# Self-attention's queries and scores issued earlier in the full steps, and the last steps reordered

## The edit

Only orders change; every instruction is kept, with its operands.

- Full steps: in part 2 `project_queries(first)` (TensorE) and its copies `keep_queries(first)` (ScalarE) are issued ahead of the output projection, the turned weights and the next keys. In part 3 `self_scores(first)` is issued after the keys and ahead of `output` and `values`.
- The two steps of `TAIL`: on TensorE the third expert product goes ahead of `attend`, and the last `output` ahead of the self-attention's values. On ScalarE the copies of the queries go behind two output copies and a pair of turned weights.
- The last stretch: on TensorE the experts of END-2 go ahead of its gates, the biases of END-2 later, and `attend` and `project_out` of END each one expert product earlier. ScalarE's `keep_attended(END)` and VectorE's `add_biases(END - 2)`, `add_attended(END)` and the `combine`s of END-1 are moved to match.

```diff
--- before.py
+++ after.py
@@ -947,6 +947,8 @@
                             route(third)
                         if b == 0 and there(old):
                             turn_last(old)
+                        if b == 2 and there(first):
+                            project_queries(first)
                         if b == 2 and there(second):
                             project_out(second)
                         if b == 3 and there(second):
@@ -960,8 +962,8 @@
                             key(after_group, after, 1)
                         if k == -1 and b == 0:
                             last_products()
-                        if b == 2 and there(first):
-                            project_queries(first)
+                        if b == 3 and there(first):
+                            self_scores(first)
                         if there(old):
                             output(old, b)
                         if there(nxt) and nxt:
@@ -980,8 +982,6 @@
                             turn_first(first)
                         if b == 2 and there(first):
                             project_values(first)
-                        if b == 3 and there(first):
-                            self_scores(first)
                     if nxt == 0:
                         for b in range(G):
                             values(nxt, b)
@@ -1011,10 +1011,10 @@
                     turn(old, 3, 0)
                     turn(old, 3, 1)
                     output(old, 2)
+                    experts(third, 2)
                     attend(second)
-                    experts(third, 2)
+                    output(old, 3)
                     project_values(first)
-                    output(old, 3)
                     project_out(second)
                     turn_gates(third)
                     if there(old + 1):
@@ -1033,20 +1033,20 @@
                 attend(END - 1)
                 project_queries(END)
                 project_out(END - 1)
+                experts(END - 2, 2)
                 turn_gates(END - 2)
-                experts(END - 2, 2)
                 self_scores(END)
                 experts(END - 2, 3)
                 turn_second(END - 1)
-                gate_biases(END - 2)
                 project_values(END)
                 experts(END - 1, 0)
                 turn_probs(END)
+                gate_biases(END - 2)
                 route(END - 1)
+                attend(END)
                 experts(END - 1, 1)
-                attend(END)
+                project_out(END)
                 experts(END - 1, 2)
-                project_out(END)
                 turn_gates(END - 1)
                 experts(END - 1, 3)
                 pe.wait_ge(least_made, 1)
@@ -1264,6 +1264,8 @@
                         if b == 1 and there(second):
                             keep_attended(second)
                         rows(b, 1)
+                        if b == 2 and there(first):
+                            keep_queries(first)
                         if b == 0 and there(old):
                             keep_last(old)
                         if b == 3 and there(second):
@@ -1278,8 +1280,6 @@
                         if there(after_group):
                             keep_key(after_group, after, 0)
                             keep_key(after_group, after, 1)
-                        if b == 2 and there(first):
-                            keep_queries(first)
                         rows(b, 3, 4)
                         if there(old):
                             keep_output(old, b)
@@ -1322,18 +1322,18 @@
                     keep_first(first)
                     keep_turned(old, 2, 0)
                     keep_turned(old, 2, 1)
-                    keep_queries(first)
+                    some(exact_excess, 8, 10)
                     keep_output(old, 1)
-                    some(exact_excess, 8, 11)
                     keep_turned(old, 3, 0)
                     keep_turned(old, 3, 1)
                     keep_output(old, 2)
-                    some(exact_excess, 11, 14)
+                    keep_queries(first)
+                    some(exact_excess, 10, 13)
                     keep_attended(second)
-                    some(exact_excess, 14, 16)
+                    some(exact_excess, 13, 16)
+                    keep_output(old, 3)
                     keep_self_values(first)
                     some(weights, 0, 4)
-                    keep_output(old, 3)
                     keep_gates(third)
                     if there(last):
                         keep_turned(last, 0, 0)
@@ -1352,8 +1352,8 @@
                 exponentials(END)
                 keep_self_values(END)
                 keep_probs(END)
+                keep_attended(END)
                 route_exponentials(END - 1)
-                keep_attended(END)
                 keep_gates(END - 1)
                 keep_second(END)
                 route_exponentials(END)
@@ -1813,24 +1813,22 @@
                 subtract_largest(END)
                 combine(END - 2, 6)
                 combine(END - 2, 7)
-                add_biases(END - 2)
                 sum_probs(END)
                 invert_sums(END)
                 normalise_probs(END)
+                add_biases(END - 2)
                 logits(END - 1)
                 likeliest(END - 1)
                 for j in range(4):
                     gates(END - 1, j)
-                for e in range(4):
-                    combine(END - 1, e)
                 add_attended(END)
                 second_statistics(END)
                 second_moments(END)
-                combine(END - 1, 4)
-                combine(END - 1, 5)
+                for e in range(4):
+                    combine(END - 1, e)
                 normalise_second(END)
-                combine(END - 1, 6)
-                combine(END - 1, 7)
+                for e in range(4, 8):
+                    combine(END - 1, e)
                 add_biases(END - 1)
                 logits(END)
                 likeliest(END)
```

## The computation

```python
x = x + cross_attention(layernorm(x), ctx)       # 16 heads of 16, sparsemax over 257 context rows
x = x + self_attention(layernorm(x))             # causal over the 32 tokens of an item, 16 heads of 16
z = layernorm(x)
probs = softmax(z @ router_w.T + router_b)       # 8 experts
e = argmax(probs)
x = x + (expert_w[e] @ z + expert_b[e]) * max(probs)
```

## Where the time went without the edit

| | before |
|---|---|
| median of 3 runs | 786.29 us (783.45 to 787.88) |
| profiled execution: time / span | 787.96 us / 786.2 us |
| TensorE busy (matmul) | 717.6 us, 91% of the span |
| VectorE busy | 682.9 us, 87% |
| ScalarE busy | 597.8 us, 76% |
| GpSimd busy | 101.9 us, 13% |
| chain that ended last | PE 65%, DVE 13%, ACT 11%, SP queue 4%, issue 3% |

### Its profile

One profiled execution on the slowest core, in us unless ns is written; L12 is line 12 of the kernel. 1 busy time (PEld: TensorE's weight loads), 2 busy tenths in 40 slices (PEclk: granted clock), 3 DMA queues, 4 the chain that ended last, 5 costly groups with the idle time before them and its releaser, 6 DMA issues.

```text
span 786.2 us, 22129 instructions
## 1 busy us (share of the span) xinstructions
PE 717.6 (91%) x7323; PEld 517.9 (66%) x7323; DVE 682.9 (87%) x3015; ACT 597.8 (76%) x2014; POOL 101.9 (13%) x365
## 2 busy tenths in 40 slices
PE   5999978888999999999999999999999967988896
PEld 4676656666667777777776776767777654756652
DVE  5899999989799999999999999999999999633553
ACT  3556999888888887888889788888888867886330
POOL 1000010101112021112011111111111102110110
PEclk9999999999999999999999999999999989999998
DMA  7142072020201203020303020211200000000000
GB/s 286 37 124 62 1 249 61 11 70 14 68 16 43 49 9 79 13 76 13 78 10 80 10 76 16 66 25 18 72 11 17 13 16 14 13 12 4 8 8 18
DMA packets 72746, 36.63 MB, mean 47 GB/s; under 512 B 66153, under 2 KB 68594, under 8 KB 70450
## 3 DMA queue, kind: packets, MB, share of 16 engines
q1 hardware_dynamic: 71184, 33.96, 16.3%
q10 hardware_dynamic: 1442, 1.19, 0.5%
HBM read 25.28 MB, written 4.46 MB: 38 GB/s over the span
## 4 chain that ended last, share of the span: by engine, by line
PE 65%; DVE 13%; ACT 11%; SPq 4%; issue 3%; DMA 1%; POOL 1%; DVEq 0%; ACTq 0%; POOLq 0%
PE quad_ps L650 9%; PE expert_ps L925 9%; PE quad_ps L666 7%; PE quad_ps L763 5%; DVE junk_v L1460 5%; PE z_ps L817 4%; PE z_ps L838 3%; ACT s_sb L1168 3%; PE expert_ps L666 3%; PE o_ps L778 3%; PE quad_ps L925 3%; PE quad_ps L689 2%; PE z_ps L650 2%; PE z_ps L866 2%; PE z_ps L799 2%
## 5 line engine op out<-in xcount | busy, mean ns | idle before, releaser
L1460 DVE SCALAR_TENSOR_TENSOR junk_v<-s_sb,tau 128x257 bf16<-128x257 f32 x512 | 222.0, 483 | 1.1
L1168 ACT ACTIVATE s_sb<-s_sb,neg 128x257 f32<-128x257 f32 x256 | 133.4, 536 | 4.6 <-POOL neg L541 4.6
L1160 ACT ACTIVATE junk_a<-s_sb,neg 128x257 bf16<-128x257 f32 x256 | 128.7, 507 | 0.0
L650 PE MATMUL quad_ps<-ctx_sb,wk 128*128 128x257 f32 x448 | 110.3, 390 | 1.3 <-ACT s_sb L1117 1.3
L1460 DVE SCALAR_TENSOR_TENSOR junk_v<-s_sb,low 128x257 bf16<-128x257 f32 x256 | 109.8, 485 | 0.6
L925 PE MATMUL expert_ps<-f_w_exp,f_xt 128*128 128x512 f32 x192 | 96.8, 627 | 0.3 <-ACT f_xt L1231 0.3
L1414 DVE MAX8 top<-s_sb 128x8 f32<-128x257 f32 x256 | 96.3, 413 | 0.6 <-ACT s_sb L1117 0.3
L650 PEld LDWEIGHTS quad_ps<-ctx_sb,wk 128*128 128x128 f32 x448 | 83.7, 197 | 14.1 <-ACT s_sb L1117 3.2
L666 PE MATMUL quad_ps<-wv,ctx_sb 128*128 128x256 f32 x352 | 87.7, 392 | 1.3 <-ACT a_t L1125 1.3
L1117 ACT ACTIVATE s_sb<-quad_ps 128x516 f32<-128x516 f32 x128 | 70.2, 609 | 17.7 <-PE quad_ps L689 17.3
L1125 ACT ACTIVATE a_t<-quad_ps 128x512 f32<-128x512 f32 x128 | 69.8, 605 | 17.8 <-PE quad_ps L763 17.7
(11 more groups left out here) (205 smaller groups left out, 1311.5 us busy)
## 6 DMA issues: line engine op xcount, KB each, us to landing
ctx_sb<-in_ctx_t SPq DMA_DIRECT2D x16, 1028.0 KB, 5.3
x_sb<-in_x SPq DMA_DIRECT2D x4, 512.0 KB, 6.0
f_w_exp<-in_w_exp SPq DMA_DIRECT2D x1, 2048.0 KB, 9.0
al_wide<-al_t SPq DMA_DIRECT2D x128, 1.0 KB
out_x<-f_acc SPq DMA_DIRECT2D x16, 128.0 KB, 3.9
q_bd<-queries SPq DMA_DIRECT2D x112, 16.0 KB, 1.9
bd<-f_q SPq DMA_DIRECT2D x112, 16.0 KB, 1.9
o_t<-o_sb SPq DMA_DIRECT2D x104, 16.0 KB, 2.8
```

The costliest lines, as they stand in the source:

```text
L650: mm = nc.tensor.matmul(key_bank(g, m)[:, 0:LK], wk[:, c, m * P:(m + 1) * P], ctx_sb[:, g % 2, b, c, :], start=(c == 0), stop=(c == NC - 1))
L1160: nc.scalar.activation(junk_a[:, r % JUNK, :], s_sb[:, g % 3, r // T, r % T, 0:LK], ACT.Relu, bias=neg4[:, g % 2, r:r + 1], accum_out=f4[: ...
L1168: ins = nc.scalar.activation(row, row, ACT.Relu, bias=neg5[:, g % 2, r:r + 1], accum_out=weight_sum[:, g % 2, r:r + 1])
L1460: newton.post(v.scalar_tensor_tensor(junk_v[:, r % JUNK, :], row, t[:, 0, r:r + 1], row, ALU.is_gt, ALU.mult, accum_out=total[:, 0, r:r + 1]))
```

## On the chip

Run time stayed within half a per cent, up by 0.49%.

The changed kernel takes 791.38 us (median of 6, 789.97 to 792.25) against 786.66 us for the kernel before on the same chip: a ratio of 1.0049, 95% interval 1.0025 to 1.0072. It is half a per cent slower. Ratios and intervals leave out executions over 1.5% above the fastest of their kernel, of which only the run of the kernel before with unread matmuls had any (four of ten).

The account below looks back on a forecast made before the run. TensorE and VectorE were taken to run level in the full steps, TensorE nearly full. Gains of 5 us (full steps), 2 (last full step) and 3 (last steps) sum to 10 us, so 776 us, range 769 to 784.

Parts of the forecast that it names:

- The full steps, 5 us expected: Full steps: self-attention scores issued ahead of an output and a values product return TensorE's 0.47 us; eleven steps, about 5 us.
- covering TensorE's wait for the gate: Each full step: earlier scores cover VectorE's 1.5 us wait, so its gate is not late and TensorE regains 0.47 us.
- The mechanism of the prediction: Full steps: scores come last, so VectorE starts late; moving them ahead of some 2.5 us of matmuls covers its wait.
- The last full step, 2 us of gain expected: Last full step: queries first start their chain sooner, but VectorE's thresholds bind the ScalarE work that follows; 2 us counted.
- earlier queries start the scores' chain 3.6 us sooner: Last full step: queries no longer stand behind the output projection, which waited 2.8 us for VectorE; chain about 3.6 us sooner.
- The two shorter steps, gain expected: Last steps: masked copies no longer hold up the output product that waited 2.4 us; part of 3 us for the end.
- the waits foreseen: The end: gates no longer wait 1.9 us for the key copy, last projection comes earlier; part of 3 us together.
- The 4.9 us that the prediction gave: Very end: VectorE waits up to 4.9 us for the last projection, which now passes two expert products.
- The rival that I named: ScalarE meets queries before keys, over 1 us lost per full step, TensorE's scores wait; about 792 us; chance of slower 0.06.

## Review

### Why the prediction was wrong

The forecast was 776 us, 10 us faster; the changed kernel took 791.4 us against 786.7, a ratio of 1.0049. The main cause is TensorE's clock in the last steps, for which the forecast had no term: behind TensorE's waits in the new orders the clock falls from 2.4 to 1.2 GHz, and the products on the chain take up to twice their time. With 18 unread matmuls (matmuls whose result nobody uses) put into those waits, all orders kept, the clock stayed at full speed behind them, the last full step and the two shorter ones took 3.1, 2.8 and 4.1 us less, and the kernel took 0.989 of the time before instead of 1.005. Of the first 786.7 us that is 778, within the forecast's range, though in part by gains that the forecast hadn't counted. The same matmuls in the kernel before gained nothing (1.0035, 0.998 to 1.009); the clock fell there in other places, so the two orders were not compared at an equally full clock.

- **The full steps, 5 us expected, none gained.** The step that failed is that covering TensorE's wait for the gate gives its 0.47 us back in each step. That wait did go. But the self-attention scores, where they stood, covered another wait: ScalarE's copy of the values out of the bank that the next cross-attention scores overwrite. With them moved away TensorE waits 0.84 us for that copy in each step, where it had not waited at all, and nine steps take 381.8 us instead of 381.1. I had counted what the product uncovers where it goes, and not what it covers where it stands. The Trainium skill's page "PSUM — Partial Sum Buffer" (section "PSUM bank collisions raise a hardware error") says that two engines must not access one bank in the same partitions at once, so a product on that bank can't fill the gap; the trace fits it, with the scores starting at 421.40 us, 0.21 us after the copy's end.

- **The first steps with self-attention, not in the sum, gained 6 us, part of it by the clock.** Before the experts join, TensorE has room (busy 91 of the 110 us from 100 to 210 us), and VectorE's wait for the scores did set the step: 7.4 us in two steps before, 0.2 us after. The first gate came at 213 to 218 us in five traces with the new order of the full steps, at 220 to 223 us in three with the old one. The mechanism of the prediction held there, in the one place where I hadn't looked for it. But ahead of this gate the clock was low for 10 to 17 us in the three and for 0 to 10 us in the five; the one of each kind with 10 us (the kernel before, and the changed one with only the shorter steps put back) lie 1.7 us apart, at 219.9 and 218.2 us. How much the order gives by itself was not shown.

- **The last full step, 2 us of gain expected, 3 to 6 us lost.** The step that failed is that earlier queries start the scores' chain 3.6 us sooner. I had read two waits there, for the output projection and for the transfer of the spread queries, and left out a third: the transposes of the second layer norm, which wait for VectorE and stand ahead of the scores in TensorE's list. The queries began 5.0 us earlier in the step, the scores 0.4. TensorE then stood 4.29 us in one piece for that norm, where it had waited 2.78 and 1.78 us before, and ran at 1.2 GHz for the ten microseconds behind it. The self-attention scores took 3.6 us instead of 2.0 and an expert product 2.95 instead of 1.98. Against a second trace of the changed kernel, in which the clock was low for as long at the start of this step, the unread matmuls took 3.1 us off it (44.6 to 41.5). The order of the full steps alone, with the rest as before, lost as much here and ended where the kernel before did (1.0002, 0.996 to 1.004).

- **The two shorter steps, gain expected, 6.3 us lost.** The forecast let the masked copies of the queries go behind without a price for what then waits for them. An output product no longer waits 2.4 us for these copies, as foreseen, but the attended values wait 2.1 us for them instead. Other short waits for ScalarE stand close ahead of the scores, and the clock falls there in both steps. They took 33.3 and 32.9 us instead of 30.6 and 29.3, and 30.6 and 28.7 with the unread matmuls in the same order: the orders cost nothing, the clock 2.8 and 4.1 us. With these two steps put back the rest of the change is faster than the kernel before, 0.9956 (0.9933 to 0.9979).

- **The last stretch, gained 4 us, by the waits foreseen and by the clock.** It took 37.7 us instead of 41.7 to 41.8 in every trace with its new order. As foreseen, TensorE's wait for the key copy ahead of the gates fell from 1.87 to 0.15 us, and VectorE's for the last output projection from 2.58 to 0.86. The 4.9 us that the prediction gave for the latter belong to an earlier group, in the first shorter step, and in the new order this projection passes one expert product, not two. In the old order the clock was also low here from 769 to 777 us, with expert products of 3.6 and 2.7 us on the chain where the new order has 1.8 and 1.7: up to 2.7 of the 4 us can be the clock. No run tells the two apart.

- **The rival that I named** was a loss on ScalarE in each full step, with the next scores waiting for keys and 792 us in all. The time came out there by luck, the mechanism did not: no wait for the keys shows in the full steps, and a steady step is longer by 0.08 us.

The Trainium skill's page "TensorE: Matmul & The Clock Gate" (Part 1, "The HAM clock gate") says that the engine runs at 1.2 or 2.4 GHz, by how busy it has been of late. The traces agree: the granted clock is 0.50 or 1.00 in stretches that lie within one level, and added activity, without use to the result, kept it at 1.00.

What stays open: how long the clock stays low at the start of the last full step differs from execution to execution of the same kernel (640 to 643 us in one trace, 636 to 646 in another), and with it the step by up to 2.6 us (42.0 and 44.6). With the unread matmuls this step still took 41.5 us against 38.8 before, with a low clock from 636 to 646 us at its start against 640 to 647. Of these 2.7 us, 2.1 lie ahead of the transposes of the second norm (27.7 us into the step against 25.6); that the clock is the whole of it was not shown. Open is also why the short waits in the first shorter step (1.2, 0.6 and 1.6 us) were followed by a low clock, and those at the same place of the kernel before (2.2 and 1.0 us) were not.

### What to carry to other kernels

Before a product is moved, look at both ends: what it fills where it goes, and which copy out of PSUM or other latency it hides where it stands. In stretches where TensorE is not full, count its idle time by pieces and not in sum, and read the granted clock behind each piece, since one wait of 4 us cost more than the two shorter ones that it replaced. Where a wait can't be avoided there, unread matmuls in it can be worth more than a better order (here 10 us in three steps); try them in each order by itself, since they helped one here and not the other.

### What the runs showed of the hardware that was not expected

Waits of 1.2, 0.6 and 1.6 us, with short pieces of work between them, were followed by a low clock (0.57 from 697 to 705 us), as was one of 4.3 us; waits of 2.2 and 1.0 us at the place of the three, in the kernel before, were not (1.00 from 648 to 717 us). And the time of one and the same kernel moves with it: with the order of the full steps alone changed, ten executions ran from 784.84 us at a mean clock of 0.984 to 796.59 us at 0.970, while the four with unread matmuls lay between 779.88 and 781.09 us at 0.990 to 0.993.
